# Moving ScalarE's transposing copy, GpSimd's row shares and the lead's order in a gated delta-rule transformer kernel

### Which function is being tuned?

```python
qkvz = hidden_states @ W_qkvz
conv = sum((xp[:, j:j + Tv, :] * conv_w[:, j] for j in range(CONV_K)))
conv = _silu(conv)
...
def step(S, inp):
    q_t, k_t, v_t, a_t, b_t = inp
    S = S * a_t[..., None, None]
    err = jnp.einsum('bhkv,bhk->bhv', S, k_t)
    v_new = (v_t - err) * b_t[..., None]
    S = S + k_t[..., None] * v_new[..., None, :]
    o = jnp.einsum('bhkv,bhk->bhv', S, q_t)
    return (S, o)
...
og = o * _silu(z)
og = og * jax.lax.rsqrt(jnp.mean(og * og, axis=-1, keepdims=True) + EPS) * norm_weight
return og.reshape(Bv, Tv, VDIM) @ W_out
```

### What does the change do?

In a step ACT's transposing copy for the next head goes behind the SiLU of q and k; in the step behind a merge the squares of the output before (`act_ss`) go ahead of the copy of Y. POOL's rows per step become 16, 3, 7, 5 in place of 14, 3, 7, 7. In the lead the modulations move, the q/k tap of a product goes in front of the SiLU of v, head 2's weight split is made earlier on ACT and VectorE, the last gram product and its block scaling go ahead of the last q/k product and taps, head 0's transposing copies go ahead of the last SiLU, and the DMAs that bring head 1's last blocks and hand all to POOL are sent ahead of those that read head 0's inverse.

```diff
--- before.py
+++ after.py
@@ -840,9 +840,9 @@
                     if kh + 3 < NKH:
                         act_split_qk(kh + 3, 1 - p)
                 else:
-                    act_y(kh, p, b, 0)
                     if merges(last[2]):
                         act_ss(*last)
+                    act_y(kh, p, b, 0)
                     if zl:
                         act_silu_z(*zl)
                     if vt:
@@ -855,10 +855,10 @@
                     act_y(kh, p, b, 1)
                     if vz:
                         act_tap0(*vz, "v", bV, cv, 2)
+                    if qk:
+                        act_silu_qk(*qk)
                     if kh + 1 < NKH and b >= 2:
                         act_turn(kh + 1, b - 2)
-                    if qk:
-                        act_silu_qk(*qk)
                     if vz:
                         act_silu_v(*vz)
                     if b == 1 and kh + 2 < NKH:
@@ -1052,7 +1052,7 @@
                 nc.gpsimd.tensor_tensor(ro[b % 2][:], ss[b % 2][:], mhalf[:, 0:4], ALU.pow).then_inc(sem("ro"), 1)
 
 
-            SPLIT = ((0, 14), (14, 17), (17, 24), (24, BLK - 1))
+            SPLIT = ((0, 16), (16, 19), (19, 26), (26, BLK - 1))
 
             def pool_split_qk(kh, p):
                 wait(nc.gpsimd, "wqk_high", kh + 1)
@@ -1209,12 +1209,12 @@
                 for b in range(B - 1):
                     sp_blocks_in(1, b)
                 sp_blocks_out(0, 0)
+                sp_blocks_in(1, B - 1)
+                sp_blocks_turn(1)
                 sp_blocks_out(0, 1)
                 sp.wait_ge(sem("zero"), 2)
                 sp_blocks_read(0)
-                sp_blocks_in(1, B - 1)
                 sp_load_qk(3)
-                sp_blocks_turn(1)
 
                 def load_ffn():
                     sp.wait_ge(sem("qk_mm"), NG)
@@ -1354,22 +1354,22 @@
                 spread_alpha(3)
                 lead_qk(2)
                 lead_gram(1)
-                lead_qk(3)
-                lead_gram(2)
-                lead_gram(3)
                 pe.wait_ge(sem("wmod_in1"), 48)
                 pe.wait_ge(sem("alb_act"), B)
                 pe.wait_ge(sem("alpha_t"), 2)
                 modulation(0, (2, 3))
+                lead_qk(3)
+                lead_gram(2)
+                modulation(0, (4, 5))
                 for g in range(B, LEAD_QK):
                     b = g - B
+                    if g == LEAD_QK - 1:
+                        lead_gram(g - 1)
                     lead_qk(g)
-                    if b == 0:
-                        modulation(0, (4, 5))
-                    if b:
+                    if g < LEAD_QK - 1:
                         lead_gram(g - 1)
-                    if 0 < b < 3:
-                        modulation(1, range(3 * b - 3, 3 * b))
+                    if b < 2:
+                        modulation(1, range(3 * b, 3 * b + 3))
                     if b < LEAD_VZ:
                         if b:
                             for c in range(NC):
@@ -1466,25 +1466,28 @@
                 lead_silu(2)
                 lead_tap0(3)
                 lead_silu(3)
+                lead_tap0(B)
                 for g in range(B, LEAD_QK):
                     b = g - B
-                    if g == 2 * B:
-                        act_split_qk(2, 0)
-                    lead_tap0(g)
+                    if g == LEAD_QK - 1:
+                        act_turn(0, 0)
+                        act_turn(0, 1)
                     lead_silu(g)
                     if b == 1:
                         act_split_vz(1, 1)
+                        act_split_qk(2, 0)
                     if b < LEAD_VZ:
                         if b:
                             act_silu_z(0, 0, b - 1)
                         act_tap0(0, 0, b, "v", bV, cv, 2)
                         if b:
                             act_vs(0, 0, b - 1)
+                    if g < LEAD_QK - 1:
+                        lead_tap0(g + 1)
+                    if b < LEAD_VZ:
                         act_silu_v(0, 0, b)
                 place_mods(5, 0, range(2, MODS))
                 place_mods(5, 1, range(MODS))
-                act_turn(0, 0)
-                act_turn(0, 1)
                 steps(act_step, 0, 0)
                 for kh in range(1, NKH):
                     steps(act_step, kh, kh % 2)
@@ -1566,11 +1569,13 @@
                 lead_bp(B - 1)
                 for g in range(B, LEAD_QK):
                     b = g - B
-                    if g == 2 * B:
+                    if g == LEAD_QK - 1:
+                        lead_bp(g - 1)
+                    lead_taps(g)
+                    if 0 < b < LEAD_QK - 1 - B:
+                        lead_bp(g - 1)
+                    if b == 2:
                         dve_split_qk(2, 0)
-                    lead_taps(g)
-                    if b:
-                        lead_bp(g - 1)
                     if g < LEAD_GRAM:
                         lead_scans(g)
                     if b < LEAD_VZ:
```

### What did one profiled run look like?

One profiled execution on the slowest core, in us unless ns is written; L12 is line 12 of the kernel. 1 busy time (PEld: TensorE's weight loads), 2 busy tenths in 40 slices (PEclk: granted clock), 3 DMA queues, 4 the chain that ended last, 5 costly groups with the idle time before them and its releaser, 6 DMA issues. The chain is left out here.

```text
span 1218.9 us, 29919 instructions
## 1 busy us (share of the span) xinstructions
PE 1091.1 (90%) x10488; PEld 951.6 (78%) x10488; DVE 926.6 (76%) x2531; ACT 798.6 (66%) x2225; POOL 733.3 (60%) x1183
## 2 busy tenths in 40 slices
PE   6685799999999999999999999999988888998985
PEld 6584688888888888888888888888877777776754
DVE  6878688988989898989889898989882435328754
ACT  6332577767777776777677777767774664119873
POOL 3173677777777777877777777778776512014111
PEclk8786999999999999999999999999998899999988
DMA  5211308222141404042222414040314130001000
GB/s 185 65 57 30 93 19 104 49 73 62 63 106 25 108 15 108 18 106 47 76 58 66 99 32 108 15 108 8 73 36 127 34 105 1 1 28 48 2 19 18
DMA packets 140870, 72.79 MB, mean 60 GB/s; under 512 B 114185, under 2 KB 130065, under 8 KB 138801
## 3 DMA queue, kind: packets, MB, share of 16 engines
q1 hardware_dynamic: 140720, 70.88, 23.1%
HBM read 57.06 MB, written 13.78 MB: 58 GB/s over the span
## 5 line engine op out<-in xcount | busy, mean ns | idle before, releaser
L1084 POOL TENSOR_TENSOR Tn<-Tn,tmp 64x31 f32<-64x31 f32 (+15 forms) x496 | 280.6, 566 | 38.9
L1081 POOL TENSOR_TENSOR tmp<-DT,Tn 64x31 f32<-64x31 f32 (+15 forms) x496 | 250.5, 505 | 70.8 <-DMA DT<-blk_in_scratch 32.1
L878 DVE SCALAR_TENSOR_TENSOR cv<-bank,cw,cv 128x255 f32<-128x255 f32 (+2 forms) x384 | 155.1, 472 | 77.5 <-ACT cv L674 76.9
L878 DVE SCALAR_TENSOR_TENSOR cqk<-bank,cw,cqk 128x255 f32<-128x255 f32 (+2 forms) x384 | 155.0, 472 | 42.9 <-ACT cqk L674 42.9
L1052 POOL TENSOR_TENSOR ro<-ss,mhalf 128x4 f32<-128x4 f32 x64 | 67.2, 1050 | 165.9 <-issue 115.1
L935 DVE SCALAR_TENSOR_TENSOR BP<-bank,cj,E 128x512 f32<-128x512 f32 (+1 forms) x256 | 144.6, 611 | 2.5 <-DVE cj L916 0.3
L485 PE MATMUL bank<-wo,OTs 128*128 128x256 f32 x512 | 137.8, 397 | 1.5 <-ACT OTs L767 1.5
L485 PEld LDWEIGHTS bank<-wo,OTs 128*128 128x128 f32 x512 | 90.0, 193 | 13.9 <-ACT OTs L767 2.0
L333 PE MATMUL bank<-sqk 128*128 128x512 f32 x128 | 72.3, 647 | 31.8 <-ACT sqk L681 21.4
L744 ACT ACTIVATE ogn<-og,ro 128x128 f32<-128x128 f32 x256 | 81.9, 400 | 17.9 <-POOL ro L1052 17.4
L324 PE MATMUL bank<-hh,wqk_hi 128*128 128x256 f32 x256 | 78.9, 308 | 13.3 <-DVE wqk_lo L897 10.0
(11 more groups left out here) (212 smaller groups left out, 3245.2 us busy)
## 6 DMA issues: line engine op xcount, KB each, us to landing
rvz<-in_L_attn_W_qkvz SPq DMA_DIRECT2D x16, 512.0 KB, 3.5
x<-alpha_scratch SPq DMA_DIRECT2D x8, 1024.0 KB, 5.6
alb<-alpha_scratch SPq DMA_DIRECT2D x7, 1024.0 KB, 5.0
rqk<-in_L_attn_W_qkvz SPq DMA_DIRECT2D x16, 256.0 KB, 2.6
wo<-in_L_attn_W_out SPq DMA_DIRECT2D x16, 256.0 KB, 4.3
blk_in_scratch<-BP SPq DMA_DIRECT2D x256, 16.0 KB, 1.5
DT<-blk_in_scratch SPq DMA_DIRECT2D x16, 256.0 KB, 3.5
tinv_scratch<-Tn SPq DMA_DIRECT2D x32, 128.0 KB, 2.1
```

The costliest lines, as they stand in the source:

```text
L878: nc.vector.scalar_tensor_tensor(d, bk[:, t * T:(t + 1) * T - s], cw[p][:, first + t, TAPS - 1 - s:TAPS - s], d, ALU.mult, ALU.add).then_i ...
L1081: pool_step_done(nc.gpsimd.tensor_tensor(t, D[:, j, j + 1:BLK].unsqueeze(2).broadcast_to([SLOTS, r, c]), T[:, j, 0:c].unsqueeze(1).broadca ...
L1084: pool_step_done(nc.gpsimd.tensor_tensor(T[:, j + 1:BLK, 0:c], T[:, j + 1:BLK, 0:c], t, ALU.subtract), t_rows(kh, j + 1))
```

### What were the times without the change?

| | before |
|---|---|
| median of 3 runs | 1222.87 us (1220.61 to 1225.87) |
| profiled execution | 1220.7 us, span 1218.9 us |
| TensorE busy | 1091.1 us (90%) |
| VectorE busy | 926.6 us (76%) |
| ScalarE busy | 798.6 us (66%) |
| GpSimd busy | 733.3 us (60%) |
| 400 to 600 us (loop): TensorE busy, granted clock | 190.12 us, 1.00 |
| 100 to 110 us (end of the lead): TensorE, VectorE busy, granted clock | 2.29, 7.51 us, 0.60 |
| 110 to 120 us: the same | 5.76, 8.21 us, 0.67 |

### What happened to the run time?

Change in run time: -3.1%.

The kernel takes 1187.03 us (median, 1180.32 to 1188.39) against 1223.26 us before on the same chip: a ratio of 0.9693, with a 95% interval of 0.9651 to 0.9735. 1198 us was forecast, with a range of 1185 to 1212 us. The profiled execution took 1186.36 us, with a span of 1184.6 us.

What follows compares the result with a forecast made beforehand. TensorE, busy about 95% of the loop at full clock, was taken to set the time; 1222.9 - 18 (SiLU wait) + 3 (longer first share) - 10 (lead) gave about 1198 us, range 1185 to 1212 us.

Steps and rivals of the forecast that it cites:

- The SiLU first wins 18 of the 21.4 us: Loop, once per head: SiLU of q and k ahead of the late transposing copy wins 18 of TensorE's 21.4 us wait.
- The longer first share costs 3 us: Next head's first step: two more POOL rows take 3 us, just fitting 3.03 us idle; 3 us lost where slack is smaller.
- The 23.0 us named for it: Loop: TensorE's wait for the normalized output, counted as unchanged because POOL takes back what the earlier squares win.
- 15 us were forecast for it: Loop: 18 us won at the SiLU wait, less 3 us lost in heads with smaller slack.
- Of 16.8 us of waits in the lead, 10 are won: Lead: TensorE's 10.0 us for split weights and 6.8 us in the first step mostly go; only 10 us counted.
- That VectorE's load would limit the gain: Lead: VectorE is busy for most of it, so only 10 of the 16.8 us are counted as won.
- The strongest way to the other side: POOL's longer first share delays each of 15 heads by 3 us, 45 us against 28 won, about 1240 us; slower 0.05.

### Why was the prediction right in direction and range, and where it was wrong?

The forecast was 1198 us, faster by 25 us; the kernel takes 1187.03 us, faster by 36 us. The main cause is that POOL's work on a head ends sooner, in two ways. In the loop the last of a head's four steps has two rows fewer, and the first two more: with the new rows alone, and every order as before, the kernel took 1207.26 us, a ratio of 0.9845. In the lead head 1's blocks reach POOL sooner: with the new lead alone it took 1212.34 us, a ratio of 0.9896. Together these give 0.9743, against 0.9693 for the whole change; with only the loop's orders put back it took 1191.31 us, 0.9725.

**"The SiLU first wins 18 of the 21.4 us": the size was near, the cause was wrong.** TensorE's wait ahead of the gram product, for the SiLU of q and k, did fall from 21.4 to 2.4 us. But the copy put behind the SiLU alone won nothing (1.0026, 0.9999 to 1.0053): TensorE then waited 16.1 and 7.2 us at the merge instead. The step that failed is that the gram product was taken as the only place where POOL's last row is felt. From that row runs a second path: the DMAs that write the inverse out and read it back in, then the merge. It took 6.3 to 6.8 us where TensorE waited for it, and before the merge stood 7.2 to 7.4 us behind the row, so this path had about 0.7 us per head to spare. A sooner last row starts both paths sooner. The new rows did so, and took the loop from 727.1 to 713.8 us over 13 heads by themselves, 11.9 us of it TensorE's idle time; with the new lead and the old orders in both kernels, they took it from 731.8 to 713.7 us (1212.34 to 1191.31 us in all). One profile of each kernel gives, from head 1's merge to head 14's:

| kernel | POOL's rows per step | time, us | of it TensorE idle, us | mean granted clock |
|---|---|---|---|---|
| before | 14, 3, 7, 7 | 727.1 | 37.7 | 1.00 |
| new lead alone | 14, 3, 7, 7 | 731.8 | 41.2 | 1.00 |
| copy behind the SiLU alone (longest of ten executions) | 14, 3, 7, 7 | 746.6 | 38.2 | 0.97 |
| whole change, rows put back (longest of four) | 14, 3, 7, 7 | 727.2 | 29.3 | 0.98 |
| new rows alone (quickest of four) | 16, 3, 7, 5 | 713.8 | 25.8 | 1.00 |
| whole change | 16, 3, 7, 5 | 714.3 | 28.2 | 1.00 |
| whole change, orders put back | 16, 3, 7, 5 | 713.7 | 25.1 | 1.00 |
| whole change, lead's q/k tap put back | 16, 3, 7, 5 | 713.0 | 25.8 | 1.00 |

The times go by the rows, the idle time not always. With the whole change but the old rows TensorE waited hardly longer than with the new ones, and 11.8 of the 12.9 us between these two profiles are the same products at a lower clock. So the new rows win by shorter waits where the orders are old. With the new orders they win mostly at the clock, which with the old rows fell behind several merges that TensorE had waited for.

**"The longer first share costs 3 us": right in kind, too small.** The wait for the normalized output rose from 13.3 to 21.5 us (168 to 940 us), so 8.2 us are lost. (The 23.0 us named for it hold 6.8 us of head 0, which the forecast counts again under the lead.) It rose as much with the rows alone (23.5 us) and with the orders put back (21.4 us). With the whole change but the old rows it was 0.7 us or less: so with old rows the wait does go, and the longer first share brings it back, as forecast; counted from there it costs about 21 us. The power that had 3.03 us of idle time ahead of it has none now. So the loop won 12.8 us over 13 heads where 15 us were forecast for it, and its last head 3.4 us more.

**"Of 16.8 us of waits in the lead, 10 are won": too small, and one of the two waits was a symptom.** 15.8 us were won ahead of head 1's merge (190.03 to 174.18 us). POOL's start on head 1 moved by 16.9 us, from 131.47 to 114.60 us, and head 1's merge follows that start by 58.6 us before and 59.6 us after; with the lead's q/k tap put back by 58.8 us, with the new rows alone by 58.7 us, and only with the new lead alone by more, 62.5 us. With it went TensorE's wait of 6.8 us for POOL in head 0. The wait of 10.0 us for the split weights, on the other hand, was replaced by waits of 7.4 and 5.8 us. That VectorE's load would limit the gain was not borne out either: with the q/k tap put back, head 0's merge came 4.9 us later and head 1's 0.6 us later, for 1189.14 against 1187.03 us. Which of the lead's edits brings the blocks sooner was not tried apart; the DMAs' new order is only argued from the trace, where the hand-over was sent at 127.50 us before, behind the reads of head 0's inverse, and at 110.94 us after, ahead of them.

**The rest.** The sum had no term for what follows head 15's merge, where the profiles differ by 2.3 us; this was not looked into. The strongest way to the other side, that the longer first share delays each head by 3 us, did not come true: it cost about 0.6 us per head (8.2 us over 13).

**What stays open.** With old rows and the new lead, the loop's orders won 1.1% (0.9786 against 0.9896), with TensorE's idle time over the 13 heads down from 41.2 to 29.3 us, and without the new lead the copy's order alone won nothing. The move of the squares was not run alone, so how this divides is not settled.

### What carries over to other kernels?

When a wait comes from a late producer, follow every path from the producer to the bound engine and take the slack of each; a reorder that frees one path can hand the wait to the next, while a sooner producer helps all. A second path shows no wait as long as the first is longer, so read it by its own time from producer to consumer (here 6.6 us of work in 7.2 us). When two kernels differ in time, compare TensorE's idle time and its clock apart. In a pipeline's start-up look for the hand-over that the first full round needs, not for the longest wait of the busiest engine.

### What did the runs show of the hardware that was not expected?

The clock went with the place of TensorE's waits, and not with their sum. Before, it waited 1.5 us per head ahead of the large gram product, and between 180 and 880 us no stretch of 4 us had a granted clock under 0.97. With the copy moved and the rows of before, the wait stood ahead of the merge, behind which come many products on 32 x 32 tiles, and the clock fell, in most cases to 0.50, behind several merges: at seven places in that range with the copy moved alone, at four with the whole change and old rows. That the place is the cause is not shown. At one of them TensorE waited 1.26 us, then counted as busy for 7.21 of 8 us, nearly all of the time, at half clock, and was at full clock again from 264 us. The Trainium skill, "TensorE: Matmul & The Clock Gate", part 1, tabulates two effective clocks, 1.2 and 2.4 GHz; the granted 0.50 and 1.00 agree. Kernels with new rows had none or one such place. In four executions of the whole change with old rows, mean clocks of 0.954, 0.961, 0.963 and 0.969 over the whole kernel go with 1206.62, 1198.60, 1198.04 and 1190.27 us; the whole change ran at 0.966 to 0.973. So a good part of the 11.3 us between old and new rows goes with the clock. The gain of the new rows alone does not: the mean clock was 0.954 to 0.967 in its four executions, and 0.956 to 0.963 in thirteen of the kernel before beside them.
